# Expert tiles of 256 places and a later issue of the zero rows, in a two-layer cross-attention kernel on one core

## The chip, the core and the metric

The kernel runs on one core of one Trainium2 chip. The metric is the device time of one execution in microseconds (us). The kernel before takes 5787.94 us in the median of three runs (5779.48 to 5789.49). The engines are PE (TensorE), DVE (VectorE), ACT (ScalarE), POOL (GpSimd) and SP (SyncE, which issues most of the DMA transfers).

## What is computed

Inputs are x (32 batches of 100 rows of 256), a context of 32 x 1444 x 256 and a mask. Four steps follow, each added to x, each on a layer norm of x:

```python
x = x + L0_xattn(ln(x), ctx)        # 16 heads of 16, softmax over 1444 places
x = x + L0_ffn(ln(x))               # silu(gate) * up, weights looked up in a table of 16
x = x + L1_xattn(ln(x), ctx, mask)  # 8-bit quantised query and output products
x = x + L1_ffn(ln(x))               # 12 experts, the top 3 for each row
# L1_ffn
probs = softmax(x @ Wr + br); top_vals, top_idx = top_k(probs, 3); ew = softmax(top_vals)
for e in range(12):
    mask = (top_idx == e).any(-1)                 # w_e: mean of ew where e is chosen
    h = relu(x @ w1[e] + b1[e])                   # 256 -> 640
    h = h @ w2[e] + b2[e]                         # 640 -> 256
    out = out + mask * (w_e * h)
out = out * (1 - 0.8 * (phi(mean over rows of out) > 0.7))
```

## The kernel before

Each engine has its own program, and semaphores join them. Up to about 4830 us the program works through **slots**. In slot A of step b, the main job is attention of layer 0 on batch b; the side job prepares layer 1 for batch b-1. In slot B of step b, the main job is attention of layer 1 on batch b-1, and the side job prepares layer 0 for batch b+1. A slot has 48 score groups (g = 0 to 47), and the place of all other work is written out by hand in tables by g (CHUNKS, MAIN_AT, SIDE_AT and so on).

A main job needs, before its first score group, qhat and khat of its batch (the split queries and keys) and three rows of row maxima, m_parts, for the first four pairs of heads; ahead of group 24 it needs m_parts for the other four. PE computes the maxima in units (L738), DVE reduces them (L1354), and `load_max(l, b, h)` (L506) writes half h of them into qhat. The side job's first unit waits for the transfers of `load_qhat` (L482, L484: eight of them) and `load_khat` (L498: 18 of them, 128 KB each) of its own batch.

The order of SP's queue is fixed. In slot A: load_qhat and load_ctx, then load_khat(1, side), then `zero_rows(side)` (L513), x_res (L533), the store of x3 (L536), load_max(0, b, 1), load_max(1, side, 0). In slot B: load_qhat(0, side), x_q, the store of c_parts (c_dram), x2_in, load_khat(0, side), load_max(1, main, 1), load_parts, the store of x2, load_max(0, side, 0). A step may be held by a semaphore, and then all behind it are. `zero_rows(b)` writes one of 32 shares of xd_dram with zeros, from an SBUF tile of three partitions: 345 rows of 1 KB, 115 to a partition. Only the expert stage needs them.

The expert stage sorts the 9600 (row, expert) pairs by expert. Every expert's places are rounded up to whole **tiles** of 128, and CT = 86 tiles cover every way in which the rows can fall. Rows are scattered to xd_dram by 75 indirect transfers of POOL, the tiles are computed, results go to yd_dram, and 75 indirect transfers bring them back. For each tile t, PE runs turn_slots (L930, four transposes), hidden (L941, five chunks of 128 hidden columns x six products of bf16 parts, 128 columns moved) and, one tile later, back (a bias product L950 and 15 products L955, 256 columns moved). The weights' addresses come from the tile's expert number, a register that PE loads for four tiles at a time. ACT applies ReLU (L1168), POOL makes the low half of the hidden rows (L1274), DVE moves the transposed rows (L1715) and the result (L1720) out of PSUM, and SP loads tiles (L621) and stores results (L627).

The zeros and the order around them, of slot A:

```python
                load_khat(1, side)
                zero_rows(side)
            if exists(b):
                hold(dv["x1"], b)
                sp.dma_start(x_res[:, :], a["x"][b]).then_inc(x_res_in, 16)
```

Of the kernel before, what the change touches and what calls it, by code (L numbers as in the profile page):

```python
# [26 lines left out]
F32 = mybir.dt.float32  # L27
# [149 lines left out]
def program(nc, a, out, ctx, sem, sems):  # L177
# [6 lines left out]
    yd_dram = nc.dram_tensor("yd_dram", (CT * 128, D), F32, kind="Internal").ap()  # L184
# [93 lines left out]
    yin = [arena[:, i * 256:(i + 1) * 256].bitcast(BF16) for i in range(4)]  # L278
    yTt = [arena[:, 1024 + i * 256:1024 + (i + 1) * 256].bitcast(BF16) for i in range(2)]
    hid = [arena[:, 1536 + i * HID:1536 + (i + 1) * HID].rearrange("p (i c) -> p i c", i=HT) for i in range(2)]  # L280
    hid_lo = [arena[:, 2816 + i * HID // 2:2816 + (i + 1) * HID // 2].bitcast(BF16) for i in range(2)]
    o_sb = [arena[:, 3456 + i * D:3456 + (i + 1) * D] for i in range(4)]
# [93 lines left out]
    e_in = sem("e_in")  # L376
# [3 lines left out]
    y_hi = sem("y_hi")  # L380
    disp = sem("disp")
    cst = sem("cst")
    tick = sem("tick")

    e = {k: sem(f"e_{k}") for k in ("var", "routed", "yT_mm", "yT", "logits", "exp", "b2_in", "acc", "small")}
# [7 lines left out]
    def hid_at(t, i):  # L393

        c = i % 2 * 128
        return bank[(GROUPS * t + i // 2) % 4][:, c:c + 128]
# [25 lines left out]
    def _(sp):  # L422
# [92 lines left out]
        def slot_a(b):  # L515
# [5 lines left out]
            if exists(side):  # L521
# [8 lines left out]
                zero_rows(side)  # L530
# [8 lines left out]
            if exists(side):  # L539
                load_max(1, side, 0)  # L540

# [43 lines left out]
        for dst, src in ((wr[:, :, :], a["Wr"].rearrange("(k p) e -> p k e", p=128)),  # L585
# [4 lines left out]
            sp.dma_start(dst, src).then_inc(e_in, 16)  # L590
# [18 lines left out]
        for k in range(3):  # L609
            sp.dma_start(b2p[k * E:(k + 1) * E, :], b2_k[:, k, :]).then_inc(e["b2_in"], 16)  # L610
# [27 lines left out]
    def _(te):  # L638
# [253 lines left out]
        te.wait_ge(e_in, 16 * N_SMALL)  # L892
# [9 lines left out]
        te.wait_ge(cst, N_CST)  # L902
# [10 lines left out]
        te.wait_ge(e["b2_in"], 48)  # L913
# [11 lines left out]
        def turn_slots(t):  # L925
# [3 lines left out]
            for c in range(4):  # L929
                last = te.transpose(tb[:, c * 128:(c + 1) * 128], yin[t % 4][:, c * 128:(c + 1) * 128], identb[:, :])  # L930
            last.then_inc(e["yT_mm"], 1)

        def hidden(t):
            te.wait_ge(e["yT"], NT + t + 1)
            n = of_tile[t]
            for i in range(HT):
                q = GROUPS * t + i // 2
                if i % 2 == 0 and q >= 4:
                    te.wait_ge(h_done, 2 * E + chunks_of(q - 4))
# [859 lines left out]
```

## Time and profile before

| | |
|---|---|
| median of 3 runs | 5787.94 us |
| the profiled execution, in all | 5800.47 us |
| its span | 5798.7 us |
| PE busy | 4561.5 us, 79% |
| DVE busy | 3722.6 us, 64% |
| POOL busy | 3127.6 us, 54% |
| ACT busy | 2474.3 us, 43% |
| granted PE clock, mean | 0.869 of full speed |

The profile is one execution, on which all durations rest. Busy shares are means over stages with different limits: slots up to 4830 us, then routing and weights, the scatter up to 5045 us, the expert loop up to 5673 us, and the way back. A matmul's duration contains its pipeline tail (about 0.2 us), so the pace of a row of matmuls is read from the distance of their starts.

### The profile page before, as it was taken

What the parts mean: (1) busy time and instruction counts of PE and PEld (TensorE: products, weight loads), DVE (VectorE), ACT (ScalarE), POOL (GpSimd) and SP (SyncE); (2) the same over time, 40 slices, a digit from 0 to 9 for tenths busy, and PEclk for the clock granted to TensorE, in tenths of its full rate; (3) what the DMA queues carried; (4) which work ended last, traced back from release to release, by engine and by line L of the source; (5) the groups of instructions that cost most, each with busy time, mean ns of one, the idle gap of its engine ahead of it and who ended that gap; (6) DMA issues with size and microseconds to landing.
All of it is one profiled execution on the core that took longest, in us unless ns stands there. A gap on an engine that the chain in (4) does not pass through costs nothing.

```text
span 5798.7 us, 125240 instructions
## 1 busy us (share of the span) xinstructions
PE 4561.5 (79%) x48185; PEld 3300.5 (57%) x48185; DVE 3722.6 (64%) x6751; ACT 2474.3 (43%) x5133; POOL 3127.6 (54%) x3450
## 2 busy tenths in 40 slices
PE   2368888888888888888888888888888874199993
PEld 1236666666666666666666666666666643066662
DVE  6957777777777777777777777777777756211113
ACT  0334555444544445445544554455544433122220
POOL 1516666666666666666666666666666646611115
PEclk7579999999999899989998998999989885599995
DMA  3253333334433333333333333343443322411113
GB/s 78 93 116 75 75 75 75 76 76 85 81 81 78 77 76 75 79 75 79 75 79 75 75 75 76 81 84 78 81 79 76 65 35 81 150 38 38 40 38 94
DMA packets 394204, 440.23 MB, mean 76 GB/s; under 512 B 103164, under 2 KB 369748, under 8 KB 389524
## 3 DMA queue, kind: packets, MB, share of 16 engines
q1 hardware_dynamic: 382900, 394.03, 32.0%
q10 hardware_dynamic: 3520, 18.48, 1.1%
q0 software_dynamic: 7200, 19.67, 1.0%
q8 instruction: 398, 6.52, 0.5%
q14 instruction: 186, 1.52, 0.1%
HBM read 177.39 MB, written 92.57 MB: 47 GB/s over the span
## 4 chain that ended last, share of the span: by engine, by line
PE 47%; DVE 26%; POOL 10%; DMA 6%; issue 5%; SPq 4%; ACT 2%; DVEq 0%; POOLq 0%; ACTq 0%
DVE mx L1354 9%; PE bank L738 7%; POOL rest L1203 7%; PE bank L716 6%; PE bank L941 6%; PE bank L671 6%; PE bank L711 5%; DMA qhat<-m_parts 4%; PE bank L690 4%; PE bank L955 3%; PE bank L806 3%; DVE y L1420 3%; PE bank L755 2%; PE bank L692 2%; DVE k_parts L1382 2%
## 5 line engine op out<-in xcount | busy, mean ns | idle before, releaser
L1203 POOL TENSOR_TENSOR rest<-probs 128x400 bf16<-128x400 f32 x3072 | 2741.5, 910 | 1824.2 <-ACT probs L998 1819.6
L1354 DVE TENSOR_REDUCE mx<-bank 100x1 f32<-100x482 f32 (+1 forms) x3072 | 1907.8, 651 | 795.1 <-PE bank L738 786.0
L998 ACT ACTIVATE probs<-bank 128x400 f32<-128x400 f32 x3072 | 1517.8, 504 | 1930.0 <-PE bank L671 1888.7
L738 PE MATMUL bank<-khat,qhat 128*100 128x482 bf16 (+1 forms) x3072 | 1211.9, 420 | 488.1 <-DVE mx L1354 401.0
L671 PE MATMUL bank<-qhat,khat 128*128 128x200 bf16 x6144 | 1128.4, 269 | 208.8 <-DMA qhat<-m_parts 199.7
L690 PE MATMUL bank<-v_mem,probs 128*128 128x33 bf16 (+1 forms) x12288 | 1209.4, 184 | 73.4 <-POOL rest L1203 65.5
L692 PE MATMUL bank<-v_mem,rest 128*128 128x33 bf16 (+1 forms) x12288 | 1178.6, 179 | 0.0
L690 PEld LDWEIGHTS bank<-v_mem,probs 128*128 128x128 bf16 (+1 forms) x12288 | 971.5, 100 | 260.0 <-POOL rest L1203 136.6
L692 PEld LDWEIGHTS bank<-v_mem,rest 128*128 128x128 bf16 (+1 forms) x12288 | 877.0, 100 | 65.3 <-issue 0.5
L671 PEld LDWEIGHTS bank<-qhat,khat 128*128 128x128 bf16 x6144 | 585.4, 107 | 498.6 <-issue 274.8
L738 PEld LDWEIGHTS bank<-khat,qhat 128*100 128x100 bf16 x3072 | 361.4, 128 | 666.0 <-DVE mx L1354 562.3
L716 PE MATMUL bank<-wv,c_parts 128*128 128x256 bf16 x4608 | 693.1, 292 | 1.7 <-DVE v_mem L1386 1.5
L711 PE MATMUL bank<-c_parts,wk 128*128 128x512 bf16 x2304 | 633.3, 386 | 23.0 <-DVE c_parts L1392 12.2
L716 PEld LDWEIGHTS bank<-wv,c_parts 128*128 128x128 bf16 x4608 | 482.9, 107 | 107.6 <-issue 9.9
L1274 POOL TENSOR_TENSOR arena<-arena 128x640 bf16<-128x640 f32 x86 | 107.7, 1253 | 518.5 <-ACT arena L1168 518.5
L1168 ACT ACTIVATE arena<-bank,b1a 128x128 f32<-128x128 f32 x430 | 139.7, 365 | 563.4 <-PE bank L941 562.9
L1382 DVE SCALAR_TENSOR_TENSOR k_parts<-bank,bk,k_parts 128x512 bf16<-128x512 f32 x384 | 285.0, 742 | 136.1 <-ACT k_parts L1014 136.1
L1720 DVE COPY arena<-bank 128x256 f32<-128x256 f32 x86 | 36.5, 425 | 518.8 <-PE bank L955 518.8
L941 PE MATMUL bank<-arena,w1a 128*128 128x128 bf16 x2580 | 359.2, 234 | 2.2
L711 PEld LDWEIGHTS bank<-c_parts,wk 128*128 128x128 bf16 x2304 | 218.6, 101 | 159.2 <-DVE k_parts L1382 14.8
L1021 ACT ACTIVATE v_mem<-bank 128x512 bf16<-128x512 f32 x384 | 239.4, 623 | 160.5 <-PE bank L716 144.5
L941 PEld LDWEIGHTS bank<-arena,w1a 128*128 x2580 | 245.1, 97 | 107.2 <-issue 6.9
(242 smaller groups left out, 4202.2 us busy)
## 6 DMA issues: line engine op xcount, KB each, us to landing
khat<-k_parts SPq DMA_DIRECT2D x1152, 128.0 KB, 6.1
c_dram<-c_parts SPq DMA_DIRECT2D x32, 1536.0 KB, 6.4
c_parts<-c_dram SPq DMA_DIRECT2D x96, 512.0 KB, 4.1
ctx_t<-in_ctxT SPq DMA_DIRECT2D x32, 1444.0 KB, 6.3
v_mem<-in_mask ACTq DMA_DIRECT2D x32, 564.1 KB
arena<-in_w SPq DMA_DIRECT2D x24, 640.0 KB, 5.8
xd_dram<-zeros SPq DMA_DIRECT2D x32, 345.0 KB
arena<-xd_dram SPq DMA_DIRECT2D x86, 128.0 KB, 2.1
```

Source lines behind the costliest of these rows:

```text
L671: last = te.matmul(o, khat[l][:, j, (t + n) * 128:(t + n + 1) * 128], qhat[l][:, j, :, :].rearrange("p s q -> p (s q)"), start=not masked, ...
L690: te.matmul(o, pb[0:r, 2 * c + 1:2 * c + 256:2], v, start=(t + n == 0 and s == 0), stop=False, skip_group_check=True)
L692: last = te.matmul(o, rest[0:r, g % 4, c:c + 128], v, start=False, stop=(t + n == KT - 1), skip_group_check=True)
L711: last = te.matmul(kv_bank[i % 2][:, :], wk[l][:, pw, k, s * 128:s * 128 + 128], c_parts[:, pc, k, c * 512:c * 512 + 512], start=(n == 0), ...
L716: last = te.matmul(kv_bank[i % 2][:, half * D:(half + 1) * D], c_parts[:, pc, k, t * 128:t * 128 + 128], wv[l][:, pw, k, :], start=(n == 0 ...
L738: te.matmul(o, qhat[l][:, j, s, :], khat[l][:, j, c * MC:c * MC + n], start=not masked, stop=True).then_inc(m_mm[l], 1)
L941: last = te.matmul(hid_at(t, i), w1a[:, n, pw, k * HID + i * 128:k * HID + i * 128 + 128], yTt[t % 2][:, (2 * py + k) * 128:(2 * py + k + ...
L998: nc.scalar.activation(probs[:, g % 4, 0:4 * S], sc_bank[g % 2][:, 0:4 * S], ACT.Exp).then_inc(exp_done[l], 1)
L1021: nc.scalar.activation(vhat[l][:, t:t + 2, :, 0:HD], kv_bank[i % 2][:, :].rearrange("p (n h d) -> p n h d", n=2, h=H), ACT.Copy).then_inc( ...
L1203: po.tensor_tensor(rest[:, g % 4, 0:4 * S], probs[:, g % 4, 0:4 * S], hi, ALU.subtract).then_inc(res_done[l], 1)
L1354: ve.tensor_reduce(mx3[:, h, s * 4 + jj, c:c + 1], mx_bank[u % 2][0:S, 0:min(MC, T - c * MC)], AX.X, ALU.max).then_inc(m_red[l], 1)
L1382: ve.scalar_tensor_tensor(k_parts[:, s, 1, c * 512:c * 512 + 512], kv_bank[i % 2][:, :], bk[l][:, s:s + 1], k_parts[:, s, 0, c * 512:c * 5 ...
```

## The change

It makes the expert tiles 256 places long (TW = 256, two halves of 128, SUBS = 2). CT falls from 86 to 49 tiles of 256, so 98 halves. hidden moves 256 columns a product. back treats each half by itself: for every hidden chunk the high part meets both parts of w2 in one product of 512 columns, whose second half of the bank is the low part's result, and the low part meets the high part of w2 in one of 256 columns; the bias product comes last. ACT copies the first half of the bank out, and DVE adds the second half to it. Tiles in SBUF move to acc's memory where arena is too small. The zero rows become 393 a share (131 to a partition), and their issue moves to the end of slot A's queue, behind load_max(1, side, 0). Several semaphores are merged with others (e_in, b2_in into attn_weights, cst into pool_pro, y_hi into h_done), with the counts raised to match. The norms of the passes stay on DVE as they were; no line of them is in the diff.

```diff
-CT = (TOPK * B * S + 127 * E) // 128
-ZERO_ROWS = 3 * (-(-CT * 128 // (3 * B)))
+TW = 256
+SUBS = TW // 128
+CT = (TOPK * B * S + (TW - 1) * E) // TW
+ZERO_ROWS = 3 * (-(-CT * TW // (3 * B)))
...
                 load_khat(1, side)
-                zero_rows(side)
             if exists(b):
...
             if exists(side):
                 load_max(1, side, 0)
+                zero_rows(side)
...
         def load_slots(t):
             wait(sp, e["yT_mm"], NT + t - 3 if t >= 4 else 0)
-            sp.dma_start(yin[t % 4], xd_dram[t * 128:(t + 1) * 128, :]).then_inc(w_in[t % 4], 16)
+            sp.dma_start(yin[t % 4], xd_dram[t * TW:(t + 1) * TW, :].rearrange("(s p) d -> p s d", p=128)).then_inc(w_in[t % 4], 16)
...
         for t in range(CT):
-            sp.wait_ge(o_ev, W_DVE + t + 1)
-            sp.dma_start(yd_dram[t * 128:(t + 1) * 128, :], o_sb[t % 4]).then_inc(x_io[t % 4], 16)
+            for h in range(SUBS):
+                n = t * SUBS + h
+                sp.wait_ge(o_ev, W_DVE + n + 1)
+                sp.dma_start(yd_dram[n * 128:(n + 1) * 128, :], o_sb[n % 4]).then_inc(x_io[n % 4], 16)
...
-            for c in range(4):
-                last = te.transpose(tb[:, c * 128:(c + 1) * 128], yin[t % 4][:, c * 128:(c + 1) * 128], identb[:, :])
+            for h in range(SUBS):
+                for c in range(4):
+                    last = te.transpose(tb[:, c * TW + h * 128:c * TW + (h + 1) * 128], yin[t % 4][:, h, c * 128:(c + 1) * 128],
+                                        identb[:, :])
...
                     last = te.matmul(hid_at(t, i), w1a[:, n, pw, k * HID + i * 128:k * HID + i * 128 + 128],
-                                     yTt[t % 2][:, (2 * py + k) * 128:(2 * py + k + 1) * 128], start=(j == 0), stop=(j == 5))
+                                     yTt[t % 2][:, 2 * py + k, :], start=(j == 0), stop=(j == 5))
...
         def back(t):
+
             te.wait_ge(lo_done, 10 + W_POOL + t + 1)
-            wait(te, o_ev, W_DVE + t - 1 if t >= 2 else 0)
-            n = of_tile[t]
-            o = bank[4 + t % 2][:, 0:D]
-            te.matmul(o, oh[:, n, :], b2p[:, :], start=True, stop=False)
-            hi = hid[t % 2].rearrange("p i c -> p (i c)").bitcast(BF16)
-            for i in range(HT):
-                for j, (part, pw) in enumerate(((0, 0), (0, 1), (1, 0))):
-                    h = hid_lo[t % 2][:, i * 128:(i + 1) * 128] if part else hi[:, 2 * i * 128 + 1:2 * (i + 1) * 128:2]
-                    last = te.matmul(o, h, w2a[:, n, pw, i * D:(i + 1) * D], start=False, stop=(i == HT - 1 and j == 2))
-            last.then_inc(o_mm, 1)
+            e_t = of_tile[t]
+            for h in range(SUBS):
+                n = t * SUBS + h
+                wait(te, o_ev, W_DVE + n - 1 if n >= SUBS else 0)
+                o = bank[4 + h]
+                hi = hid[t % 2].rearrange("p i c -> p (i c)").bitcast(BF16)
+                for i in range(HT):
+                    c = i * TW + h * 128
+                    te.matmul(o[:, :], hi[:, 2 * c + 1:2 * (c + 128):2], w2a[:, e_t, :, i * D:(i + 1) * D], start=(i == 0),
+                              stop=(i == HT - 1), skip_group_check=True)
+                    te.matmul(o[:, 0:D], hid_lo[t % 2][:, c:c + 128], w2a[:, e_t, 0, i * D:(i + 1) * D], start=False, stop=False,
+                              skip_group_check=True)
+                te.matmul(o[:, 0:D], oh[:, e_t, :], b2p[:, :], start=False, stop=True, skip_group_check=True).then_inc(o_mm, 1)
...
+        def evac_hi(t):
+
+            for h in range(SUBS):
+                n = t * SUBS + h
+                ac.wait_ge(o_mm, n + 1)
+                wait(ac, o_ev, W_DVE + n - 1 if n >= SUBS else 0)
+                nc.scalar.activation(o_hi[h], bank[4 + h][:, 0:D], ACT.Copy).then_inc(e["exp"], 1)
+
...
         def evac_out(t):
-            ve.wait_ge(o_mm, t + 1)
-            ve.wait_ge(x_io[t % 4], 16 + 16 * (t // 4))
-            ve.tensor_copy(o_sb[t % 4], bank[4 + t % 2][:, 0:D]).then_inc(o_ev, 1)
+
+            for h in range(SUBS):
+                n = t * SUBS + h
+                ve.wait_ge(e["exp"], 2 + n + 1)
+                ve.wait_ge(x_io[n % 4], 16 + 16 * (n // 4))
+                ve.tensor_tensor(o_sb[n % 4], bank[4 + h][:, D:2 * D], o_hi[h], ALU.add).then_inc(o_ev, 1)
```

## Rows read from the trace of the kernel before

**Rows 1.** The page, part 4: the chain that ended last, by engine.
```profile
PE 47%; DVE 26%; POOL 10%; DMA 6%; issue 5%; SPq 4%; ACT 2%; DVEq 0%; POOLq 0%; ACTq 0%
```

**Rows 2.** One line's instructions: durations in ns, then first and last start.
```profile
L930 PE MATMUL bank<-identb,arena x344: 216/218/314, 5056.9 to 5657.3; 128*128 128x128 bf16 x172
...
L955 PE MATMUL bank<-w2a,arena x1290: 272/281/421, 5067.4 to 5672.7; 128*128 x185
```

**Rows 3.** Timeline of PE in the expert loop: start, us, instructions, idle before.
```profile
5292.43 4.02 PE L941 MATMUL bank<-arena,w1a 128*128 128x128 bf16 x30
...
5296.58 2.19 PE L955 MATMUL bank<-w2a,arena 128*128 x15
...
5268.01 3.24 PE L955 MATMUL bank<-w2a,arena 128*128 x15
...
5271.31 0.89 PE L941 MATMUL bank<-arena,w1a 128*128 128x128 bf16 x13
...
5285.12 0.38 PE L930 MATMUL bank<-identb,arena 128*128 128x128 bf16 x4 [1.37 <-issue]
```

**Rows 4.** The chain in order of time in slots A and B: start, us.
```profile
2524.06 0.66 PE bank L716 x6
...
2570.30 0.66 PE bank L711 x3
```

**Rows 5.** Groups of instructions, shapes kept apart: busy us, mean ns, idle before.
```profile
L1140 ACT ACTIVATE ytmp<-bank 128x256 f32<-128x256 f32 x25 | 9.6, 383 | 16.6 <-PE bank L897 16.6
...
L1263 POOL TENSOR_TENSOR w1a<-arena,w1a 128x1280 bf16<-128x1280 f32 x1 | 2.8, 2826 | 0.0
...
L1715 DVE COPY arena<-bank 128x512 bf16<-128x512 bf16 x86 | 35.9, 417 | 120.0 <-PE bank L930 120.0
```

**Rows 6.** Waits, whole span and slot 2499.2:2569: us in total, times, longest.
```profile
PE bank L671 <- DMA qhat<-m_parts: 199.7, 64, 8.4
...
PE bank L671 <- DMA qhat<-m_parts: 7.9, 2, 7.3
```

**Rows 7.** Timeline of SP's queue in slots A and B: start, us.
```profile
2522.69 0.84 SPq L513 DMA_DIRECT2D xd_dram<-zeros  x1
2523.58 4.25 SPq L533 DMA_DIRECT2D x_res<-in_x  x1
...
2567.85 1.91 SPq L482 DMA_DIRECT2D qhat<-q_parts  x3
...
2575.07 14.02 SPq L498 DMA_DIRECT2D khat<-k_parts  x18
```

**Rows 8.** The chain in order of time around the wait of slot A.
```profile
2528.51 0.34 DVE x L1480
2528.87 2.41 SPq L536
...
2531.38 3.23 SPq L506
2534.66 6.25 DMA qhat<-m_parts
...
2567.01 1.81 DMA qhat<-m_parts
```

**Rows 9.** Stretches: busy us (instructions) of five engines, granted clock, DMA share, GB/s.
```profile
2535.90:2539.50 3.60, 0.00 (x0) 0.00 (x0) 0.00 (x0) 0.00 (x0) 0.00 (x0) 0.63 0.12 24
...
2567.70:2574.00 6.30, 5.45 (x52) 3.35 (x53) 3.87 (x7) 2.98 (x6) 3.76 (x5) 1.00 0.14 28
2574.00:2596.00 22.00, 17.64 (x190) 11.75 (x189) 18.41 (x30) 9.81 (x19) 11.44 (x14) 0.97 0.97 189
2596.00:2602.00 6.00, 6.00 (x69) 4.91 (x68) 3.37 (x8) 3.46 (x7) 2.56 (x3) 0.81 0.01 3
```

**Rows 10.** Timeline of PE: the first score group after the wait, and the side's first maximum.
```profile
2541.05 0.49 PE L671 MATMUL bank<-qhat,khat 128*128 128x200 bf16 x2 [7.32 <-DMA qhat<-m_parts]
...
2598.90 0.59 PE L738 MATMUL bank<-khat,qhat 128*100 128x482 bf16 x2
```

More of the change, by code:

```diff
@@ L276, in program @@
     w_stage2 = [arena[:, i * 1280:(i + 1) * 1280] for i in range(4)]
[L278 to L282, printed above, removed]
+    hid = [arena[:, i * HT * TW:(i + 1) * HT * TW].rearrange("p (i c) -> p i c", i=HT) for i in range(2)]
+    hid_lo = [arena[:, 2560 + i * HT * TW // 2:2560 + (i + 1) * HT * TW // 2].bitcast(BF16) for i in range(2)]
+    o_hi = [arena[:, 3840 + i * D:3840 + (i + 1) * D] for i in range(SUBS)]
+    tile_mem = acc[:, :, :].rearrange("p n d -> p (n d)")
+    yin = [tile_mem[:, i * 512:(i + 1) * 512].bitcast(BF16).rearrange("p (s c) -> p s c", s=SUBS) for i in range(4)]
+    yTt = [tile_mem[:, 2048 + i * 512:2048 + (i + 1) * 512].bitcast(BF16).rearrange("p (c t) -> p c t", c=4) for i in range(2)]
+    o_sb = [tile_mem[:, 3072 + i * D:3072 + (i + 1) * D] for i in range(4)]
     got = [[arena[:, (i * TOPK + r) * D:(i * TOPK + r + 1) * D] for r in range(TOPK)] for i in range(4)]
@@ L379, in program @@
     got_in = [sem(f"got_in{i}") for i in range(4)]
-    y_hi = sem("y_hi")
     disp = sem("disp")
-    cst = sem("cst")
     tick = sem("tick")
-    e = {k: sem(f"e_{k}") for k in ("var", "routed", "yT_mm", "yT", "logits", "exp", "b2_in", "acc", "small")}
+    e = {k: sem(f"e_{k}") for k in ("var", "routed", "yT_mm", "yT", "logits", "exp", "acc", "small")}
     h_mm, h_done, lo_done = sem("h_mm"), sem("h_done"), sem("lo_done")
@@ L393, in hid_at @@
     def hid_at(t, i):
-        c = i % 2 * 128
-        return bank[(GROUPS * t + i // 2) % 4][:, c:c + 128]
+        c = i % 2 * TW
+        return bank[(GROUPS * t + i // 2) % 4][:, c:c + TW]
     def chunks_of(q):
@@ L890, in logits @@
             last.then_inc(e["logits"], 1)
-        te.wait_ge(e_in, 16 * N_SMALL)
+        te.wait_ge(attn_weights, 16 * (N_DMA + N_SMALL))
         for n in range(NT):
@@ L901, in _ @@
         logits(NT - 1)
-        te.wait_ge(cst, N_CST)
+        te.wait_ge(pool_pro, N_PRO + N_CST)
         te.wait_ge(e["routed"], AT_SUMS)
@@ L912, in _ @@
         te.wait_ge(e["routed"], AT_PLACES)
-        te.wait_ge(e["b2_in"], 48)
+        te.wait_ge(attn_weights, 16 * (N_DMA + N_SMALL + 3))
         te.sem_inc(tick, 1)
@@ L966, in _ @@
         back(CT - 1)
-        te.wait_ge(cst, N_CST + 3)
+        te.wait_ge(pool_pro, N_PRO + N_CST + 3)
         for n in range(NT):
@@ L974, in _ @@
         last.then_inc(e["logits"], 1)
-        te.wait_ge(e["exp"], 3)
+        te.wait_ge(e["exp"], 2 + SUBS * CT + 1)
         for k in range(2):
@@ L978, in _ @@
         last.then_inc(e["logits"], 1)
-        te.wait_ge(e["exp"], 4)
+        te.wait_ge(e["exp"], 2 + SUBS * CT + 2)
         te.wait_ge(e["small"], 2)
@@ L1136, in _ @@
                 ac.wait_ge(e["routed"], n // 5 + 1)
-                nc.scalar.activation(y_rows[:, n:n + 5, 0:D], X[:, n:n + 5, :], ACT.Copy).then_inc(y_hi, 1)
+                nc.scalar.activation(y_rows[:, n:n + 5, 0:D], X[:, n:n + 5, :], ACT.Copy).then_inc(h_done, 1)
             ac.wait_ge(e["yT_mm"], n + 1)
@@ L1163, in _ @@
                                                                       min_val=0, max_val=E - 1)
-            wait(ac, o_mm, t - 1)
+            wait(ac, o_mm, SUBS * (t - 1))
             for i in range(HT):
@@ L1168, in _ @@
                 nc.scalar.activation(hid[t % 2][:, i, :], hid_at(t, i), ACT.Relu, bias=b1e[:, experts[t % 4], i:i + 1]).then_inc(h_done, 1)
+            if t:
+                evac_hi(t - 1)
+        evac_hi(CT - 1)
         ac.wait_ge(e["logits"], NT + 2)
@@ L1271, in _ @@
         for t in range(CT):
-            po.wait_ge(h_done, 2 * E + (t + 1) * HT)
+            po.wait_ge(h_done, 5 + 2 * E + (t + 1) * HT)
             full = hid[t % 2].rearrange("p i c -> p (i c)")
-            po.tensor_tensor(hid_lo[t % 2], full, full.bitcast(BF16)[:, 1:2 * HID:2], ALU.subtract).then_inc(lo_done, 1)
+            po.tensor_tensor(hid_lo[t % 2], full, full.bitcast(BF16)[:, 1:2 * HT * TW:2], ALU.subtract).then_inc(lo_done, 1)
         for k in range(4):
-            po.wait_ge(x_io[k], 16 + 16 * len(range(k, CT, 4)))
+            po.wait_ge(x_io[k], 16 + 16 * len(range(k, SUBS * CT, 4)))
         for n in range(NT):
@@ L1631, in _ @@
             link(ve.memset(order[:, i:i + 1], float(E - i)))
-        ve.wait_ge(e_in, 16 * N_SMALL)
+        ve.wait_ge(attn_weights, 16 * (N_DMA + N_SMALL))
         link(ve.memset(b2p[:, :], 0.0))
@@ L1639, in _ @@
         ve.tensor_copy(wp2b[:, :], wp2[:, 0:1].to_broadcast([128, 128])).then_inc(e["small"], 1)
-        ve.wait_ge(cst, 3)
+        ve.wait_ge(pool_pro, N_PRO + 3)
         ve.tensor_copy(iota_f[:, :], iota_i[:, :]).then_inc(e["small"], 1)
@@ L1680, in _ @@
         link(ve.tensor_tensor(w_e[:, 0, :], bank[5][:, 0:E], w_e[:, 1, :], ALU.mult))
-        link(ve.tensor_scalar(tl[:, :], bank[5][:, E:2 * E], 1.0 / 128.0, 127.0 / 128.0 - 0.5 + 1.0 / 256.0, ALU.mult, ALU.add))
+        link(ve.tensor_scalar(tl[:, :], bank[5][:, E:2 * E], 1.0 / TW, (TW - 1) / TW - 0.5 + 0.5 / TW, ALU.mult, ALU.add))
         link(ve.tensor_scalar(tl[:, :], tl[:, :], MAGIC, -MAGIC, ALU.add, ALU.add))
@@ L1759 @@
 N_CST = 7
+N_PRO = 5
 def kernel(**inputs):
```

47 lines of the change are left out of this document (23 added, 24 removed).

## The prediction

> **What bounds the kernel now.** I read the page's chain first [rows 1]. It is split among PE, DVE, POOL and DMA, so no one engine's share prices an edit, and each has to be costed in its own stretch. The diff touches two stretches: SyncE's queue in every attention slot (up to 4830 us), and the expert loop, from the first transpose of slots at 5056.9 to the last back matmul at 5672.7 [rows 2]. That loop is 616 us of the span, 7.15 us for each of its 86 tiles. In the slots I then read the waits, SyncE's queue, the chain around one wait, and the DMA share by stretch.
>
> **Expert loop.** PE's timeline of one tile [rows 3] shows the 30 matmuls of hidden in 4.02 us and the 15 of back in 2.19 us: 133 ns apart in both, though one moves 128 columns and the other 256. So the columns don't set the pace. Two rows of the same group show what does. Under the lower clock (1.2 GHz) back takes 3.24 us, 213 ns each, and the matmuls of hidden behind it then start 56 ns apart (13 in 0.89 us, the last one's 0.22 us tail included): they had been issued meanwhile. PE's sequencer needs 133 ns for a matmul with an address from a register, and the array waits for it. For the array itself the chain gives 110 ns for 256 columns (0.66 us for 6) and 217 ns for 512 (0.66 for 3) [rows 4].
>
> A tile now: 46 such matmuls (30 + 15 + the bias) x 0.133 = 6.12; 4 transposes 0.25; every fourth tile the expert numbers are loaded, a gap of 1.37 [rows 3], 0.34 a tile; the rest up to 7.15, 0.44, is small holes in the sequencer's stream. After: tiles of 256 places, 49 of them, with 30 matmuls in hidden and 2 x (5 + 5 + 1) in back, 52 in all: 6.92; 8 transposes 0.50; 0.34; holes 0.44 x 52/46 = 0.50. That is 8.26 us x 49 = 405 us, against 615: -210. The array's own need (8 x 0.056 + 30 x 0.110 + 10 x 0.217 + 12 x 0.110 = 7.2 us) stays below that. The ends of the loop grow: nothing covers the last low half on POOL, which is now 128x1280, 2.83 us by a subtract of that shape [rows 5], about twice the present one, and two evacuations follow instead of one: +3. Net **-207 us**.
>
> The Trainium skill, "TensorE: Matmul & The Clock Gate", section on the 56 ns, puts back-to-back matmuls at N / 2.4 GHz plus 2.5 ns. Hidden would then fall to 3.3 us and a tile to some 7.6, the loop to 370. The rows contradict it for these addresses: 128 columns are 133 ns apart and not 56.
>
> The other engines stay under 8.26 us a tile. ScalarE: an activation of 128x256 out of PSUM takes 0.38 [rows 5], so five and two copies are 2.7. POOL: 2.83. VectorE: its copies of a tile double and an add is put behind each ScalarE copy, under 2 us by twice the row of 128x512 [rows 5]. Their cover is PE's next hidden (4 us) ahead of each back; were it gone, one would see POOL's 2.8 us per tile. Both new waits on o_ev (PE's and ScalarE's) ask for an evacuation two halves back, which is a tile earlier. Behind ScalarE's wait for o_mm only the next tile's first ReLU is queued, and PE asks for that four groups later. The merged semaphores cost nothing: every wait keeps its position in the count.
>
> **Zero rows, where they stood.** In slot A SyncE issues the zero rows after the 18 transfers of khat and ahead of x_res, x3 and load_max(0, b, 1). PE stands at the 25th score group, waiting for the last of these: 199.7 us in 64 waits, 8.4 the longest [rows 6]. In the slot I looked at, the zeros are issued at 2522.69 and the four transfers behind them take 4.25, 2.41, 3.23 and (the other half of load_max) about 2 us to issue, where those of load_qhat take 0.64 [rows 7, 8]; m_parts lands at 2540.9 and PE, idle for 7.3 us, since 2533.7, goes on at 2541.05 [rows 10]. Meanwhile DMA is busy 0.12, two of its 16 engines, with 24 GB/s [rows 9]. So the zeros (3 source rows of 115 KB each) go through a few engines in some 14.4 us (345 KB at 24 GB/s), m_parts (3 rows too) stands behind them, and SyncE is held back as well. Taking them away: x3 is held by VectorE until 2528.87, so m_parts would be issued at 2529.2 to 2530.6 and, with the 1.81 us that it takes undisturbed [rows 8], land at 2532.4, ahead of 2533.7. The wait goes whole. What stays is the short wait at the slots' starts, 0.6 us (two waits of 7.9 in this slot A, the longer 7.3), 32 of the 64. Gain 199.7 - 19 = **-180 us**.
>
> **Zero rows, where they go.** They are issued after load_max(1, side, 0), at 2567.8, and directly behind them is the next slot's load_qhat: eight transfers, then x_q, c_dram, x2_in and the 18 of khat for the side batch. DMA is nearly idle until 2574 (0.14), but from 2574 to 2596 it is 0.97 busy, and khat is down at 2596 [rows 9]. PE wants it at 2598.9, for the first maximum of the side [rows 10]. So the spare time is 2.9 us. The zeros now are 393 rows (3 x 131, for 49 x 256 places): 16.4 us at 24 GB/s, until about 2585. Rows 7 and 8 say that SyncE gets one transfer in per 2 to 4 us while they drain, five or six of the eight. The rest of load_qhat (0.6 to 0.8 each) and three short issues follow, so the first khat transfer is issued some 20 us after the zeros, where it is 7.3 now (2575.07): 12.7 us later. The stretch from there to khat's landing is DMA-bound and moves as it is. PE then waits 12.7 - 2.9, about 10 us, in each slot B that has a side batch and zeros ahead of it: 30 of them, **+300 us**. The bounds: if SyncE weren't held, the three engines would still have 16.4 us ahead of their 22 us of work, of which 6 are spare before 2574; if those three then ran their descriptors twice as fast as in the crowd, 16.4 - 6 - 11 leaves nothing late: 0. Above: 16.4 + 1 us unshortened, less 2.9: 14.5 us, 435. I take 10, as the row of issues is that of this same kernel under the same load.
>
> The Trainium skill, "DMA: Bandwidth & Descriptors", section on why a DMA increments its semaphore by 16, says that a transfer uses the largest number of engines, up to 16, that divides its outer dimension, and the lowest-numbered ones; and that each engine takes its ring in order. Three rows are three engines, the same three for zeros and m_parts, and part of all 16 for khat. The 0.12 of the row agrees. By that rule the end of the slot's queue is the worst place for 393 rows rather than a free one.
>
> **Sum** against the profiled execution (5798.7 of span, 5800.5 in all): 5800.5 - 207 - 180 + 300 = 5713. The median of the runs shown lies 12.5 lower, 5787.9; so **5701 us**. PE falls to the lower clock after the present wait and would after the new one, which I let cancel.
>
> **Rivals.**
> (a) The new place costs little (0 to 5 us a slot): the idle DMA before 2574, and three engines that catch up. Then 5401 to 5550. For it: the idle stretch. Against it: the held issues, in every slot A.
> (b) Slower than before: the same mechanism as in the sum, with a price above its break-even. Gains of 387 us are used up at 12.9 us a slot; at 14.5 the time is 5836. It decides if SyncE is held for the whole drain and no wait behind PE's is shortened.
> (c) The new wait is there but the loop is at the array's pace: 35 us less, 5666; little speaks for it [rows 3].
> (d) The loop gains less, as PE's two halves of back wait for their evacuation: 0.8 us a tile, 5740. The slack of a whole tile speaks against it.
> That the change doesn't do what it says is small: the zeros stay on the same three rows, so (b) is its form here.
>
> **Numbers.** Forecast with (c) and (d): 0.58 (5610 to 5776). (a) 0.19 and 0.02 for no new wait at all. (b) 0.16. Between them, within 0.2% of before (about what a measurement can tell from no change): 0.05. Range for 8 in 10: 5500 to 5810. Faster 0.79, same 0.05, slower 0.16.
>
> **What would show it.** Right: the wait of L671 for m_parts falls from 199.7 to some 20; PE idles about 10 us ahead of the side's first L738 in slots B, with SyncE's L482 taking 2 to 4 us each; the DMA stretch of 0.97 begins at 20 instead of 7 us behind the slot's change; the loop takes some 405 us, its matmuls in hidden 133 ns apart. Wrong: no idle time ahead of L738 in slot B (a); hidden's matmuls 110 ns apart (c); or the wait for m_parts staying for another cause, which adds 180.

## The result and the profile after

The changed kernel takes 5709.38 us in the median of four runs (5707.46 to 5720.73); the kernel before took 5785.13 beside it. The ratio is 0.987, with a 95% interval of 0.986 to 0.989: 1.3% faster, clear of the noise. The forecast for the median was 5701. The profiled execution is 5720.7 us in all, 5719.0 of span; the forecast's own sum for it was 5713.

I read the same views as before. The waits of PE come first: what PE waited for, us in total, times, longest.

```profile
PE bank L742 <- issue: 398.5, 62, 13.7
...
PE bank L675 <- DMA qhat<-m_parts: 19.7, 33, 2.6
```

The first line answers to the one of the kernel before just below, the second to [rows 6].

```profile
PE bank L738 <- issue: 71.6, 32, 13.6
```

(L675, L742, L720 and L484 of the changed kernel are L671, L738, L716 and L482 of the one before.) The wait for m_parts has gone from 199.7 to 19.7 us, and a wait ahead of the side job's maxima (L742) has grown by 326.9, 10.9 for each of the 30 slots B with zeros ahead. The profile calls its releaser "issue", because the transfer that ended last isn't tied to it; SP's queue shows which one it is. SP's timeline across one change of slot:

```profile
2485.69 0.71 SPq L515 DMA_DIRECT2D xd_dram<-zeros  x1
2486.51 11.99 SPq L484 DMA_DIRECT2D qhat<-q_parts  x3
...
2506.19 14.09 SPq L500 DMA_DIRECT2D khat<-k_parts  x18
```

Three transfers of load_qhat take 11.99 us to issue behind the zeros, where three took 1.91 [rows 7]. The first khat transfer is issued 20.5 us after the zeros (forecast: some 20). The chain in order of time for the same slot:

```profile
2512.91 0.66 PE bank L720 x6
...
2515.37 12.31 issue
2527.69 1.01 PE bank L742 x2
2528.70 1.28 PE bank L720 x6
```

PE stands for 12.31 us, and khat is down just ahead of 2527.69. Then six matmuls that took 0.66 take 1.28. Stretches of that slot (us, busy us of PE, PEld, DVE, ACT and POOL with their instructions, granted clock, DMA share, GB/s) show why:

```profile
2505.80:2515.40 9.60, 6.57 (x73) 4.88 (x71) 8.98 (x17) 3.20 (x8) 4.62 (x6) 1.00 1.03 267
2515.40:2527.70 12.30, 0.01 (x1) 0.04 (x2) 0.56 (x1) 0.32 (x1) 0.89 (x2) 0.63 0.98 129
2527.70:2536.00 8.30, 8.30 (x74) 6.56 (x75) 3.72 (x7) 2.28 (x5) 2.52 (x3) 0.73 0.24 66
```

The DMA-bound stretch begins 20 us after the slot's change and not 7 [rows 9]. The granted clock falls during the idle time and is 0.73 in the 8.3 us after it, a mixture of 1.2 and 2.4 GHz.

The chain that ended last, by engine, against [rows 1]:

```profile
PE 48%; DVE 26%; issue 11%; POOL 10%; ACT 2%; DMA 2%; SPq 1%; DVEq 0%; POOLq 0%; ACTq 0%
```

DMA and SyncE's queue have nearly left it (2% and 1%, after 6% and 4%), and "issue", which now holds the new wait, has doubled. Their sum is nearly unchanged: the stall has moved.

The score groups and the expert loop, one line's instructions each (ns min/median/max, first and last start in us):

```profile
L675 PE MATMUL bank<-qhat,khat x6144: 246/249/374, 169.4 to 4967.4; 128*128 128x200 bf16 x199
...
L935 PE MATMUL bank<-identb,acc x392: 216/219/314, 5198.7 to 5573.2; 128*128 128x128 bf16 x196
...
L966 PE MATMUL bank<-b2p,oh x98: 272/273/273, 5211.5 to 5592.1; 128*128 128x256 bf16 x98
```

The same line of score groups in the kernel before:

```profile
L671 PE MATMUL bank<-qhat,khat x6144: 246/249/374, 169.6 to 4825.2; 128*128 128x200 bf16 x199
```

So the slots end 142.2 us later, and the loop lasts 393.4 us instead of 615.8 [rows 2], -222.4. Together that is -80.2, and the spans differ by -79.7: nothing else in the kernel moved. One tile in PE's timeline (start, us, instructions):

```profile
5301.68 0.61 PE L935 MATMUL bank<-identb,acc 128*128 128x128 bf16 x8
5302.12 3.80 PE L947 MATMUL bank<-acc,w1a 128*128 128x256 bf16 x30
5305.88 0.39 PE L962 MATMUL bank<-w2a,arena 128*128 x1
5306.10 0.27 PE L964 MATMUL bank<-w2a,arena 128*128 x1
5306.21 0.38 PE L962 MATMUL bank<-w2a,arena 128*128 x1
...
5309.35 0.61 PE L935 MATMUL bank<-identb,acc 128*128 128x128 bf16 x8
```

From start to start: transposes 0.44, hidden 3.76, back 3.47, where a product of 512 columns is followed after 0.22 us and one of 256 after 0.11, the array's own pace [rows 4].

### The profile page after: what moved, and what is told of

Its sections match the earlier page's. It is cut to its first block, busy times and chain, and to the rows that moved or that the text cites. A ratio compares the mean times of both kernels' runs of the same rounds, so it can differ in the third digit from the quotient of the medians.

```text
span 5719.0 us, 120295 instructions
## 1 busy us (share of the span) xinstructions
PE 4339.5 (76%) x46609; PEld 3170.1 (55%) x46825; DVE 3730.8 (65%) x6726; ACT 2470.1 (43%) x5046; POOL 3149.2 (55%) x3413
## 4 chain that ended last, share of the span: by engine, by line
PE 48%; DVE 26%; issue 11%; POOL 10%; ACT 2%; DMA 2%; SPq 1%; DVEq 0%; POOLq 0%; ACTq 0%
DVE mx L1375 9%; PE bank L742 9%; PE bank L720 8%; POOL rest L1224 7%; PE bank L675 6%; PE bank L715 5%; PE bank L694 4%; PE bank L947 3%; PE bank L810 3%; DVE y L1441 3%; PE bank L696 3%; PE bank L759 2%; PE bank L962 2%; DVE k_parts L1403 2%; POOL xd_dram L1290 1%
## 5 line engine op out<-in xcount | busy, mean ns | idle before, releaser
L742 PE MATMUL bank<-khat,qhat 128*100 128x482 bf16 (+1 forms) x3072 | 1214.0, 421 | 817.9 <-DVE mx L1375 403.0
L675 PE MATMUL bank<-qhat,khat 128*128 128x200 bf16 x6144 | 1126.4, 268 | 29.4 <-DMA qhat<-m_parts 19.7
L742 PEld LDWEIGHTS bank<-khat,qhat 128*100 128x100 bf16 x3072 | 362.0, 128 | 997.1 <-DVE mx L1375 564.1
L675 PEld LDWEIGHTS bank<-qhat,khat 128*128 128x128 bf16 x6144 | 586.2, 107 | 308.6 <-issue 74.2
L720 PE MATMUL bank<-wv,c_parts 128*128 128x256 bf16 x4608 | 701.1, 294 | 1.6 <-DVE v_mem L1407 1.4
L715 PE MATMUL bank<-c_parts,wk 128*128 128x512 bf16 x2088 | 589.3, 383 | 37.9 <-DVE c_parts L1413 11.3
L720 PEld LDWEIGHTS bank<-wv,c_parts 128*128 128x128 bf16 x4608 | 487.3, 108 | 115.4 <-issue 20.1
L1024 ACT ACTIVATE k_parts<-bank,bk 128x512 bf16<-128x512 f32 x384 | 263.8, 687 | 81.5 <-PE bank L715 30.1
L1407 DVE TENSOR_TENSOR v_mem<-bank,v_mem 128x512 bf16<-128x512 f32 x384 | 262.7, 684 | 54.9 <-ACT v_mem L1031 54.8
L1295 POOL TENSOR_TENSOR arena<-arena 128x1280 bf16<-128x1280 f32 x49 | 113.7, 2320 | 289.3 <-ACT arena L1186 289.3
L1744 DVE TENSOR_TENSOR acc<-bank,arena 128x256 f32<-128x256 f32 x98 | 41.6, 424 | 307.5 <-ACT arena L1176 307.5
L1186 ACT ACTIVATE arena<-bank,b1a 128x256 f32<-128x256 f32 x245 | 104.3, 471 | 214.8 <-PE bank L947 213.7
```

Source lines behind the costliest of these rows:

```text
L675: last = te.matmul(o, khat[l][:, j, (t + n) * 128:(t + n + 1) * 128], qhat[l][:, j, :, :].rearrange("p s q -> p (s q)"), start=not masked, ...
L715: last = te.matmul(kv_bank[i % 2][:, :], wk[l][:, pw, k, s * 128:s * 128 + 128], c_parts[:, pc, k, c * 512:c * 512 + 512], start=(n == 0), ...
L720: last = te.matmul(kv_bank[i % 2][:, half * D:(half + 1) * D], c_parts[:, pc, k, t * 128:t * 128 + 128], wv[l][:, pw, k, :], start=(n == 0 ...
L742: te.matmul(o, qhat[l][:, j, s, :], khat[l][:, j, c * MC:c * MC + n], start=not masked, stop=True).then_inc(m_mm[l], 1)
L1024: nc.scalar.activation(k_parts[:, s, 0, c * 512:c * 512 + 512], kv_bank[i % 2][:, :], ACT.Identity, bias=bk[l][:, s:s + 1]).then_inc(kv_hi ...
L1407: ve.tensor_tensor(vhat[l][:, t:t + 2, :, HD:2 * HD], kv_bank[i % 2][:, :].rearrange("p (n h d) -> p n h d", n=2, h=H), vhat[l][:, t:t + 2 ...
```

## The experiments

Three questions: whether the place of the zero rows is what costs, what makes it cost, and what the expert loop's pace is. All comparisons are of medians with the kernel before run beside; where two experiments are compared closely, I use the ratios or the profiled spans, as the kernel before itself took from 5761 to 5790 us beside them.

Two profiles differ even where no edit is. The slots are the same in the changed kernel, e8, e9 and e9b, and yet the last score group starts at 4967.4, 4942.1, 4947.2 and 4959.8 us. A difference of under some 30 us between the slots of two profiles is therefore not resolved. The wait ahead of the maxima agrees better (398.5, 396.6, 381.5 and 397.4 us), and the loop of kernels with the same loop within 1 us.

### The two halves apart

**e1_tiles_only**, the changed kernel with the rows at their old place:

```diff
                 load_khat(1, side)
+                zero_rows(side)
...
                 load_max(1, side, 0)
-                zero_rows(side)
```

> The changed kernel with one edit undone: the zero rows (393 now) are issued where the kernel before issued them, behind load_khat(1) in slot A; the expert tiles of 256 stay. Theory T1 (three source partitions give three DMA engines, which move these rows at about 24 GB/s, and whatever is queued behind them on SP and goes through those engines comes later by what is left of that): the 30 waits of slot B go (30 x 12.4 us by the slots' lengths, -372) and the 31 waits of slot A come back (31 x 7.4 = +230) and are longer by 48 more rows (48 of 1 KB at 24 GB/s = 2.0 us, +62): 5709 - 80 = about 5630 us, range 5600 to 5660. Rival R1 (the place costs nothing of its own, both places cost alike): 5700 to 5715 us.

Measured: 5643.66 us, ratio 0.975 (0.973 to 0.977). PE's waits and the score groups:

```profile
PE bank L675 <- DMA qhat<-m_parts: 271.3, 64, 10.6
PE bank L742 <- issue: 70.7, 31, 13.6
...
L675 PE MATMUL bank<-qhat,khat x6144: 245/249/375, 168.6 to 4891.8; 128*128 128x200 bf16 x199
```

The wait ahead of the maxima is gone and the one for m_parts is back, longer by 71.6 us than in the kernel before: 2.3 us a slot for 48 more rows. The place costs, and so does the count. The change would have been better without its later issue, by 1.2%. The time lies in T1's range (5600 to 5660), and R1 (5700 to 5715) is out.

**e2_late_only**, the kernel before with the later issue alone:

```diff
                 load_khat(1, side)
-                zero_rows(side)
...
                 load_max(1, side, 0)
+                zero_rows(side)
```

> The kernel before with one edit of the change alone: its 345 zero rows are issued at the end of slot A's queue. Expert tiles of 128 stay. T1: slot A gains 31 x 7.4 = 230 us, slot B loses 30 x (12.4 - 2.0 for the 48 rows fewer) = 312 us: 5785 + 82 = about 5867 us, range 5840 to 5900; the move taken alone makes the kernel slower. Rival R1 (both places cost alike): 5780 to 5790 us. The prediction on record (slot A -180, slot B +300 for the larger count) would give 5785 - 180 + 30 x 8 = 5845 us.

Measured: 5880.79 us, ratio 1.015 (1.013 to 1.018): 1.5% slower, clear of the noise, and in T1's range.

```profile
PE bank L738 <- issue: 332.7, 63, 13.5
...
PE bank L671 <- DMA qhat<-m_parts: 20.8, 33, 2.8
...
L671 PE MATMUL bank<-qhat,khat x6144: 246/249/374, 168.2 to 4904.9; 128*128 128x200 bf16 x199
```

The slots end 79.7 us later than in the kernel before (T1: 82; the medians are 94 apart), with a new wait of (332.7 - 71.6) / 30 = 8.7 us a slot B for 345 rows. R1 is out. So the kernel is faster by its tiles alone, and the move of the rows takes a part of that back.

### What makes the place cost

**e3_between**, the changed kernel with the rows in a third place, between the loads of maxima:

```diff
+                zero_rows(side)
                 load_max(1, side, 0)
-                zero_rows(side)
```

> The changed kernel with zero_rows(side) ahead of load_max(1, side, 0) in slot A, not behind it: between the transfers of the maxima, where the DMA engines are nearly idle. T1: in this place nothing that TensorE needs soon is behind the rows; slot B falls back to its 72.3 us (-12.4 x 30 = -372) and slot A stays at 60.8 us: about 5340 us, up to 5400 if load_max(1) comes 1 to 2 us late for its reader. Rival R3 (the rows cost their 16 us wherever they stand, since the next load of maxima is late by them): 5600 to 5710 us, with the waits moved to the maxima that were queued behind them.

Measured: 5334.14 us, ratio 0.922 (0.918 to 0.925). Both waits are gone:

```profile
PE bank L742 <- issue: 67.2, 31, 11.4
PE bank L675 <- DMA qhat<-m_parts: 20.9, 34, 2.7
...
L675 PE MATMUL bank<-qhat,khat x6144: 246/249/375, 169.1 to 4574.6; 128*128 128x200 bf16 x199
```

SP's timeline in that place:

```profile
2412.32 0.72 SPq L515 DMA_DIRECT2D xd_dram<-zeros  x1
2438.91 1.45 SPq L508 DMA_DIRECT2D qhat<-m_parts  x2
```

SP has nothing to issue for 26 us behind the zeros, since load_max(1) is held until its maxima are made. The same 393 rows then cost no wait of PE's that the profile shows, and R3 is out. Against the changed kernel PE's waits fall by 331.3 us and the slots end 392.8 us earlier; 61.5 of that is not in this wait. Part of it is in the clock behind the wait. This is e3's stretch around the first maximum of a slot B (at 2471.60), 8.3 us with PE busy throughout as in the row of the changed kernel at 2527.70:

```profile
2470.00:2478.30 8.30, 8.30 (x109) 7.18 (x108) 4.54 (x9) 4.09 (x10) 4.28 (x6) 0.95 0.19 47
```

The clock is 0.95, not 0.73. Over all 30 slots B, the 8.3 us from the first maximum on have a mean of 0.73 in the changed kernel and 1.00 in e3. What that costs is seen in PE's busy time up to the last score group, first in the changed kernel, then in e3:

```profile
169.40:4967.40 4798.00, 3848.69 (x43188) 2820.95 (x43401) 3389.83 (x6130) 2266.64 (x4617) 2803.06 (x3165) 0.88 0.37 75
169.10:4574.60 4405.50, 3800.17 (x43403) 2786.29 (x43401) 3385.56 (x6130) 2265.89 (x4617) 2802.82 (x3165) 0.91 0.40 82
```

The difference is 48.5 us (the first row has 215 records fewer, which can only make it smaller); with the other profiles of the same slots (3831.6 in e8 to 3869.4 in e9b) it is 31 to 69. So a stall costs its length and some 1 to 2 us more at the lower clock behind it.

**e4_sixteen_rows**, the late place with a source of 16 partitions:

```diff
-ZERO_ROWS = 3 * (-(-CT * TW // (3 * B)))
+ZERO_ROWS = 16 * (-(-CT * TW // (16 * B)))
-    zeros3 = sb(p1, "zeros3", [3, NP, S], BF16)
+    zeros3 = sb(p1, "zeros3", [16, NP, S], BF16)
-            sp.dma_start(rows, zero.to_broadcast([3, ZERO_ROWS // 3, 2 * D])).then_inc(out_sem, 16)
+            sp.dma_start(rows, zero.to_broadcast([16, ZERO_ROWS // 16, 2 * D])).then_inc(out_sem, 16)
```

> The changed kernel with the zeros at its own late place, but from a source of 16 partitions instead of 3 (400 rows a slot, so 1.8 per cent more of them). T1: the 16.4 us are those of three engines; over sixteen the same 400 KB take 2 to 4 us, and slot B's wait of 10.4 us falls to 0 to 2 us: 5340 to 5410 us. Rival R4 (the price is in the target, writes of 1 KB rows to DRAM or the transfer's 393 descriptors on SP, whatever engines carry them): the waits stay at 8 to 10 us and the time at 5640 to 5710 us.

Measured: 5362.4 us, ratio 0.926 (0.924 to 0.929). The wait and SP's timeline:

```profile
PE bank L742 <- issue: 94.9, 49, 13.5
```

```profile
2454.16 0.64 SPq L515 DMA_DIRECT2D xd_dram<-zeros  x1
2454.93 4.85 SPq L484 DMA_DIRECT2D qhat<-q_parts  x3
```

The same place and nearly as many rows (400), but khat's first issue comes 10.9 us after the zeros' (2465.05) and not 20.5: where it is 7.3 without zeros ahead, SP is held for 3.6 us and not 13.2. R4 is out: what costs is the number of source partitions. 27.7 us of waits remain over the third place. The DMA share while the rows drain, in the changed kernel and in e4:

```profile
2486.50:2498.50 12.00, 10.22 (x110) 6.47 (x111) 8.99 (x16) 6.86 (x13) 7.44 (x9) 1.00 0.18 29
2455.00:2459.80 4.80, 4.48 (x36) 2.73 (x36) 1.93 (x4) 1.63 (x4) 2.51 (x4) 0.64 0.74 87
```

That is 0.18 x 16 = 2.9 engines for three partitions, and 11.8 in the mean for sixteen. The Trainium skill, "DMA: Bandwidth & Descriptors", section on why a DMA increments its semaphore by 16, has the largest count up to 16 that divides the outer dimension decide how many DMA engines share a transfer; the two shares agree with that rule, and going from 3 to 16 took nearly all of the price away.

**e6_double_zeros**, a second, equal transfer behind the first:

```diff
             sp.dma_start(rows, zero.to_broadcast([3, ZERO_ROWS // 3, 2 * D])).then_inc(out_sem, 16)
+            more = pad_dram.rearrange("(b p r) d -> b p r d", b=B, p=3)[b]
+            sp.dma_start(more, zero.to_broadcast([3, ZERO_ROWS // 3, 2 * D])).then_inc(pad_sem, 16)
```

> The changed kernel with a second transfer of 393 zero rows, to an array that nothing reads, right behind the first at the end of slot A's queue. T1 (the rows cost what three DMA engines need for them, and all of a further row lies on the path): 393 more rows of 1 KB at 24.5 GB/s are 16.4 us a slot, the wait of slot B grows from 10.4 to about 27 us and the kernel by 30 x 16.4 = 490 us, to about 6200 us, range 6150 to 6280. Rival R5 (the rows end beside other work, and the wait is set by the number of transfers or by the place in the queue): 5710 to 5800 us.

Measured: 6192.64 us, ratio 1.069 (1.064 to 1.073); span 6201.6. The wait, and SP's timeline across one change of slot:

```profile
PE bank L746 <- issue: 878.6, 62, 28.3
```

```profile
2706.01 5.45 SPq L518 DMA_DIRECT2D pad_dram<-zeros  x1
2711.56 22.80 SPq L485 DMA_DIRECT2D qhat<-q_parts  x3
```

(878.6 - 398.5) / 30 = 16.0 us a slot for 393 rows of 1 KB: 25 GB/s, all of it on the path. It is the price that the sum took from [rows 9]. R5 is out.

**e11_between_sixteen** puts two of the remedies together (e4's source in e3's place).

> The changed kernel with both remedies: the rows between the two loads of maxima, and from a source of 16 partitions. Theory: with three engines in that place the rows already end some 10 us ahead of the next issue of maxima (issued at 2412.3, 16.4 us long, load_max(1) at 2438.9), so nothing is left to win: 5320 to 5350 us, as with the place alone. Rival: the rows still slow some transfer or the evacuations' buffers in that place, and sixteen engines give 15 us or more back: under 5320 us.

Measured: 5299.95 us beside 5761.03 for the kernel before, ratio 0.920 (0.918 to 0.923). The interval overlaps that of the third place alone (0.922), and the spans are 5320.7 and 5324.1: the medians stand 34 us apart on two chips, and the kernel before stands 25 us apart there too. As it stands the time is under the 5320 that the rival asked for; on the scale of e3 (5786 for the kernel before) it is 5323, inside the theory's range. What is left between the two, some 10 us, isn't resolved, and the 15 us or more of the rival are not there.

**e10_between_128** is the kernel before with its 345 rows in the third place, so the tiles stay at 128.

> The kernel before (expert tiles of 128) with its zero rows between load_max(0) and load_max(1) of slot A. It tells whether the two halves of the change add up. If the loop's gain and the place of the rows are independent, this kernel stands the loop's 222 us above the one with tiles of 256 and the rows in the same place (5334 + 222 = 5556 us), and 31 x 7.4 to 7.8 us below the kernel before (5545 to 5560 us); so 5540 to 5565 us. Rival: the tiles of 256 give or take something in the main part too (their larger count of zero rows, their place in memory): the two sums come apart by over 20 us.

Measured: 5531.84 us beside 5761.03, ratio 0.960 (0.957 to 0.963). As it stands that is under the 5540 to 5565 expected; on the scale of 5786 it is 5555, inside them. The span is 5535.3. The profiled spans of this and e3 differ by 211.2, the loops by 223 (616 and 393), so in the slots this one is some 12 us the faster, on another chip, which isn't resolved. The halves add up within that; the rival's 20 us are not reached.

### What sets the loop's pace

**e7_fixed_experts_128** and **e8_fixed_experts_256** make PE's expert number a constant, in the kernel before and in the changed one:

```diff
         def expert_of(t):
-            if t % 4 == 0:
-                n = min(4, CT - t)
-                _, got_e = nc.values_load_multi_w_load_instructions(te_i[0:1, t:t + n], engines=[mybir.EngineType.PE],
-                                                                    min_val=0, max_val=E - 1)
-                of_tile.update(zip(range(t, t + n), got_e))
+            of_tile[t] = t * E // CT
```

> The kernel before (tiles of 128), with TensorE's expert number of each tile a constant of the program and not a register's value; ScalarE still reads the real one. The outputs are so not the reference's: TensorE multiplies most tiles by another expert's weights; all sizes, transfers and counts are the same. Theory T2 (a matmul whose weight and bias address is computed from a register is issued at most every 133 ns, whatever its columns): without the register the 30 hidden products of 128 columns start 56 ns apart and the 15 of 256 columns 109 ns apart, a tile takes 3.7 to 4.5 us and not 7.16, the loop 320 to 390 us and not 616, the kernel 5490 to 5560 us. Rival R2 (133 ns is what loading the weights for each product costs, or the evacuations set the pace): the loop stays at 600 to 616 us, the kernel at 5770 to 5785 us.

Measured: 5498.28 us, ratio 0.950 (0.947 to 0.953). One tile of PE's timeline, against [rows 3]:

```profile
5292.28 0.39 PE L925 MATMUL bank<-identb,arena 128*128 128x128 bf16 x4
5292.51 1.84 PE L936 MATMUL bank<-arena,w1a 128*128 128x128 bf16 x30
5294.18 0.27 PE L945 MATMUL bank<-b2p,oh 128*128 128x256 bf16 x1
5294.29 1.80 PE L950 MATMUL bank<-w2a,arena 128*128 128x256 bf16 x15
5296.19 0.40 PE L925 MATMUL bank<-identb,arena 128*128 128x128 bf16 x4
```

The 30 products take 1.67 us from start to start (56 ns each) instead of 4.02, and the loop 332.0 us (5022.3 to 5354.3) instead of 615.8. The evacuations and the loads of weights are the same, so R2 is out. What the register adds is a row of its own, on the queue of weight loads. In the kernel before:

```profile
L941 PEldq FUSED_REGOPS  x2580: 51/55/60, 5058.5 to 5668.0; - x199
L941 PEld LDWEIGHTS bank<-arena,w1a x2580: 95/96/151, 5058.8 to 5668.1; 128*128 x199
```

There is one such register operation for each of the 2580 products, and none in e7. How 133 ns come of it (the operation takes 55 and the weight load 96) is not shown. The Trainium skill's N / 2.4 GHz plus 2.5 ns ("TensorE: Matmul & The Clock Gate", section on the 56 ns) holds here with constant addresses, 56 ns at 128 columns and 109 at 256. With a register's address and no products issued ahead, the starts are 133 ns apart at either width.

> The same edit on the changed kernel (tiles of 256), so its outputs aren't the reference's either: TensorE multiplies most tiles by another expert's weights. T2: the hidden products stay at the 109 ns of their columns all through, the array sets every pace: 0.45 + 30 x 0.109 + 3.48 = 7.2 us a tile, the loop 353 to 360 us and not 393, the kernel 5670 to 5680 us. So the loop of 256 places is then no faster than that of 128 with constant experts. Rival R2: no change, 5705 to 5715 us.

Measured: 5662.99 us, ratio 0.979 (0.975 to 0.983). PE's timeline:

```profile
5303.43 3.44 PE L942 MATMUL bank<-acc,w1a 128*128 128x256 bf16 x30
5306.71 0.38 PE L957 MATMUL bank<-w2a,arena 128*128 128x512 bf16 x1
```

Hidden is 3.28 us (T2: 3.27), back 3.47 in every tile (in the changed kernel 3.48 in the median), and the loop 355.3 us (T2: 353 to 360). The kernel is faster than the 5670 to 5680 expected: its slots end 25 us earlier in the profile than the changed kernel's, for which the edit gives no reason. Without the register, tiles of 256 are slower than those of 128 (355.3 against 332.0): they carry 12544 places and not 11008. Their gain is only that fewer, wider products are issued.

**e9_narrow_back** and **e9b_narrow_back** split back's product of 512 columns in two, in the changed kernel:

```diff
-                    te.matmul(o[:, :], hi[:, 2 * c + 1:2 * (c + 128):2], w2a[:, e_t, :, i * D:(i + 1) * D], start=(i == 0),
-                              stop=(i == HT - 1), skip_group_check=True)
+                    for pw in range(2):
+                        te.matmul(o[:, pw * D:(pw + 1) * D], hi[:, 2 * c + 1:2 * (c + 128):2], w2a[:, e_t, pw, i * D:(i + 1) * D],
+                                  start=(i == 0), stop=(i == HT - 1), skip_group_check=True)
```

> The changed kernel with the 512-wide product of back split into its two halves of 256 columns: the same columns, 16 products a half of the tile and not 11, the same result. T2: back's 32 products are then at the 133 ns of a register address and not at the array's pace, 4.26 us instead of 3.48 in the median tile, and hidden starts with no backlog, 30 x 0.133 + 0.1 to 0.2 = 4.15 instead of 3.81: 49 x 1.0 to 1.15 = 50 to 56 us more, 5755 to 5770 us. Rival R6 (only the columns count: the array is busy for the same time): no change, 5705 to 5720 us.

Measured: 5782.75 us, ratio 0.999 (0.997 to 1.001). That is above the 5755 to 5770 expected, and the result isn't the same: with two start flags in one bank (start=True on a product begins a new sum), part of the sum is lost in this version. The next has start=(i == 0 and pw == 0) and computes all of it.

> The 512-wide product of back again split into two of 256, now with a start flag on the first product of a bank alone. In the split before, the second start in the same bank came behind a product of the first half. If that was what changed the result there, it is a matter of flags and not of time: the loop takes 461 us as it did there, 68 us more than the changed kernel's 393, and the kernel 5770 to 5785 us.

Measured: 5756.98 us beside 5761.03, ratio 0.998 (0.996 to 1.000), which is 5782 on the scale of 5786 and so inside the range. PE's timeline of e9b:

```profile
5300.47 4.11 PE L947 MATMUL bank<-acc,w1a 128*128 128x256 bf16 x30
```

The loop takes 461 us in both, some 68 more than with the wide product, for the same columns: R6 is out. T2 had 50 to 56 and was too low. Hidden is 4.11 us in the mean, near the 4.15 foreseen, but back is 4.83 in the mean and 4.49 in the median where 4.26 was foreseen: its 32 products have the small holes of the sequencer's stream again. The product of 512 columns, then, brings 68 of the loop's 222 us.

## Why the prediction was right, and where its steps missed

**The wait taken away** (-180): 199.7 to 19.7, -180.0. The reading was that m_parts stands behind the zeros on the engines of three partitions, while SP is held. e1 and e3 show the place; e4 shows the number of partitions and e6 the rate, both at the late place. How the price of slot A splits between the held issue and the busy engines no run shows; in the trace both are there, the transfers that SP is held over and m_parts itself, landing after 6.25 us and not 1.81 [rows 8]. The forecast took the 0.12 of its row as agreement with three engines, but 0.12 x 16 is 1.9, and the stretch is the end of the drain; the 0.18 of the changed kernel's stretch at 2486.50 is 2.9. That an engine takes its ring in order, which the forecast puts in the section on the semaphore, stands in another section of the Trainium skill, "DMA: Bandwidth & Descriptors": Queues, rings and completion order.

**The new wait** (+300): measured +326.9, 10.9 us a slot B and not 10. The mechanism is as worked out: the issue of khat 20.5 us after the zeros, its landing 21.4 us after that, unshortened. The bounds' lower end, in which three engines catch up, is excluded by the wait itself and by e6, where 393 further rows, 16.4 us by the forecast's rate, cost 16.0. This term is under-sized by 27 us.

**The clock** (let cancel): the slots end 142.2 us later, and the waits' balance is 326.9 - 180.0 = 146.9, so it cancels within 5, finer than two profiles agree. It is not nothing on either side. PE is busy in the slots for 3788 to 3800 us without either stall (e10 and e3), 3823 to 3864 with those of slot A (e7 and the kernel before), and 3832 to 3869 with those of slot B (the changed kernel, e8, e9 and e9b). Either kind costs some 25 to 80 us beyond its length, and the two can't be told apart.

**The loop** (-207): -222.4, with the ends +0.9 where +3 was put (from the last matmul to the end, 126.0 us before and 126.9 after). The step that failed is the sum of a tile by one pace, 52 products at 133 ns with holes of 0.50, 8.26 us. It measured 393.4 / 49 = 8.03. Back isn't at the sequencer's pace: by 22 products at 133 ns it would be 2.93 us, while its columns need 3.49 by the forecast's own 10 x 0.217 + 12 x 0.110, and it takes 3.47 in the tile shown. What the sequencer gains there it spends on hidden, whose first 18 or so products (the median of the 49 tiles) then start 109 ns apart and the others 133, so hidden takes 3.76 and not 3.99, and the holes of back are hidden. So the tile is under two limits in turn, the array in back and at hidden's start, the sequencer in the rest. Neither the forecast (sequencer alone, 8.26) nor rival (c) (array alone, 7.2; e8 has it, at 355 us) names that mixture. The size was off by 15 us, in the direction of (c).

The misses against the profiled execution are +27 (slot B), -5 (clock) and -15 (loop and its ends): +7, where 5720.7 and the forecast's 5713 (5713.5 unrounded) lie 7 to 8 apart. The step to the median (-12.5) was -11.3. That the sum came so near is in part luck: the wait that was too small and the loop that was too slow offset each other.

**The rivals.** (a), the new place costs little, fell: 10.9 us in every slot B. (b), a price over 12.9 us, fell too, but by 2 us a slot of the forecast's break-even: at e6's 16.0 us for 393 rows, some 50 rows more would have reached it. For the move alone its sign is right (e2, 1.5% slower). (d), back waits for its evacuations, fell: PE's idle time ahead of L962 is 1.9 us in the whole loop.

```profile
L962 PE MATMUL bank<-w2a,arena x490: 379/379/390, 5209.9 to 5591.8; 128*128 x164
its engine sat idle before it (us, times) until:
  issue: 1.9, 10
```

What the forecast did not ask is whether a third place existed. The trace of the kernel before would have shown it: from 2541 to 2566 SP is held at load_max, and the DMA share is 0.01 for longer than the 16 us of the zeros.

```profile
2541.00:2566.00 25.00, 23.30 (x281) 16.99 (x282) 18.71 (x32) 15.29 (x31) 19.51 (x21) 0.81 0.01 2
```

That place was worth 375 us, where the change brought 76.

## What to carry to other kernels

Price a background transfer by the engines that its outer dimension gives it, and put it where the queue behind it is held anyway for longer than it drains; or give its source 16 partitions, and its place then mattered by 28 us here and not by 375. When a stall is removed by moving its cause, work out who is behind the new place in the same way: here the move by itself lost 1.5%, which the gain of another edit hid. Where matmuls take their addresses from a register, count products and columns, each against its own limit, stage by stage: a wide product helps by letting the sequencer run ahead.

## What the runs showed of the hardware beyond the forecast

- A stall of PE of 8 to 12 us costs 1 to 2 us more than its length: the granted clock is 0.73 in the 8.3 us behind it, against 1.00 at the same point without the stall (means over 30 slots, changed kernel and e3).
- A matmul with a register's address brings a register operation of 55 ns with its weight load, and the products start 133 ns apart; with constant addresses 128 columns are 56 ns apart (e7). Together with the loads of the expert numbers that is 284 us of the kernel before.
- While 131 rows of 1 KB for each of three engines drain, SP is held for 12 us over three small transfers; with 25 rows for each of 16 engines, 4.85 (e4). A second such transfer right behind takes 5.45 us to issue, and the three transfers behind both 22.80 (e6).
- With a second start flag in a PSUM bank, on a product for the other half, part of the sum is lost; with one flag for the bank it isn't (e9, e9b). Which half lost it no run shows.
